# One mask instruction per eight units, or four small ones per step, in a graph-attention kernel

### What is the reference?

```python
for i in range(2):
    h  = layer_norm(x, ln1_g[i], ln1_b[i])
    xl = (h @ Wl[i] + bl[i]).reshape(n, 2, 128)
    xr = (h @ Wr[i] + br[i]).reshape(n, 2, 128)
    e  = leaky_relu(xl[src] + xr[dst], 0.2)
    score = einsum('ehd,hd->eh', e, att[i])
    ex = exp(score - segment_max(score, dst)[dst])
    alpha = ex / (segment_sum(ex, dst)[dst] + 1e-16)
    g = segment_sum(xl[src] * alpha[..., None], dst).reshape(n, 256) + gat_b[i]
    x = x + (g @ proj_W[i] + proj_b[i])
    x = x + mlp(layer_norm(x, ln2_g[i], ln2_b[i]))
return layernorm(x0 + x)
```

### Which lines change?

The mask of a step's two units is now formed one step ahead, by one `tensor_scalar` of 128x64 for each 128 edges, four in a step, each with `row_no` as its one tensor input and a column of `cyc_t` as a scalar for each partition. They stand behind the one-hots of the same step. The ring of masks shrinks from 16 units to 4. Apart from this the subtraction that forms `rest` (first remainder of the split into three bf16 parts, first layer only) moves from the end of the step to behind `base`.

```diff
-    diff = sb("diff", [P, RING * K, HW], BF16)
+    diff = sb("diff", [P, 2 * M * K, HW], BF16)
...
-            def differ(c):
-
-                o = c % 2 * HALF
-                n = min(HALF, NU - c * HALF)
-                v.tensor_tensor(diff[:, o * K:(o + n) * K, :],
-                                s["row_no"][:, :].unsqueeze(1).to_broadcast([P, n * K, HW]),
-                                row_bc(s["cyc_t"][:, c * HALF * K:(c * HALF + n) * K], HW), ALU.not_equal
-                                ).then_inc(diff_ready, 1)
+            def differ(g):
+
+                for u in of_step(g):
+                    for t in range(K):
+                        m = v.tensor_scalar(diff[:, u % (2 * M) * K + t, :], s["row_no"][:, :],
+                                            s["cyc_t"][:, u * K + t:u * K + t + 1], None, ALU.not_equal)
+                m.then_inc(diff_ready, 1)
...
-                    v.wait_ge(diff_ready, u // HALF + 1)
+                    v.wait_ge(diff_ready, i + 1)
...
-                    o = u % RING * K
+                    o = u % (2 * M) * K
...
-                for c in range(1, -(-NU // HALF)):
-                    if c * HALF in of_step(i + 1):
-                        hold(v, base_ready, -(-(c - 1) * HALF // M))
-                        differ(c)
                 if of_step(i):
                     bases(i)
+                if not last:
+                    for t in nodes(i, 16):
+                        v.wait_ge(hi_ready, t + 1)
+                        v.tensor_tensor(rest[t % 2][:, :], xrf[t % 2][:, :], split[t % 2][:, 0, :], ALU.subtract
+                                        ).then_inc(rest_ready, 1)
                 if of_step(i + 1):
                     hold(v, z_ready, (i - 1) * M + M)
                     one_hot(i + 1)
+                    hold(v, base_ready, i)
+                    differ(i + 1)
...
                 if not last:
-                    for t in nodes(i, 16):
-                        v.wait_ge(hi_ready, t + 1)
-                        v.tensor_tensor(rest[t % 2][:, :], xrf[t % 2][:, :], split[t % 2][:, 0, :], ALU.subtract
-                                        ).then_inc(rest_ready, 1)
```

More of the change, by code:

```diff
@@ L918, in edge_pass @@
         split = two("split", [3, HD], BF16)
-    HALF = RING // 2
     STEPS = NO + 7
```

### Where does the old version spend its time?

One profiled execution on the slowest core, in us unless ns is written; L12 is line 12 of the kernel. 1 busy time (PEld: TensorE's weight loads), 2 busy tenths in 40 slices (PEclk: granted clock), 3 DMA queues, 4 the chain that ended last, 5 costly groups with the idle time before them and its releaser, 6 DMA issues. The chain is left out here.

```text
span 2306.1 us, 75334 instructions
## 1 busy us (share of the span) xinstructions
PE 1818.2 (79%) x22500; PEld 1282.6 (56%) x22500; DVE 1665.1 (72%) x6686; ACT 1340.2 (58%) x3455; POOL 1598.5 (69%) x1656
## 2 busy tenths in 40 slices
PE   1557888888888888888864788888888888888884
PEld 1135666566665665665642565666656666566663
DVE  6746778777777777777754677777777777777774
ACT  2434666666666656666652456666566665666654
POOL 1577777777777777777705777777777777777750
PEclk6878999999999999999976899999999999999996
DMA  1545555555555555555504555555555554555530
GB/s 58 169 141 146 147 151 152 155 151 154 150 153 153 153 145 157 148 150 152 142 22 116 144 147 146 152 148 153 150 144 155 147 150 140 147 158 148 152 107 9
DMA packets 227668, 320.57 MB, mean 139 GB/s; under 512 B 47889, under 2 KB 157574, under 8 KB 227270
## 3 DMA queue, kind: packets, MB, share of 16 engines
q0 software_dynamic: 75072, 208.30, 34.0%
q1 hardware_dynamic: 152198, 107.47, 15.7%
HBM read 295.61 MB, written 19.99 MB: 137 GB/s over the span
## 5 line engine op out<-in xcount | busy, mean ns | idle before, releaser
L957 POOL DMA_INDIRECT rows<-table,src_t x1564 | 1551.3, 992 | 482.9 <-issue 475.2
L1074 PE MATMUL psum<-ident,rows 128*128 128x128 f32 x3128 | 529.8, 294 | 66.7 <-DMA rows<-table,src_t 66.5
L1239 ACT COPY hold_s<-psum 128x256 f32<-128x256 f32 x392 | 145.6, 371 | 742.8 <-PE psum L1058 741.2
L1168 ACT ACTIVATE lz<-psum 128x512 f32<-128x512 f32 x782 | 465.8, 596 | 77.0 <-PE psum L1077 76.6
L1143 PE MATMUL psum<-rows,wgt 128*32 128x129 f32 x6256 | 260.2, 283 | 283.2 <-DVE acc L1417 254.9
L1074 PEld LDWEIGHTS psum<-ident,rows 128*128 128x128 f32 x3128 | 351.3, 146 | 221.0 <-issue 137.9
L1417 DVE SCALAR_TENSOR_TENSOR acc<-acc,keep,psum 128x129 f32 x782 | 272.0, 348 | 277.4 <-issue 206.2
L1143 PEld LDWEIGHTS psum<-rows,wgt 128*32 128x32 f32 x6256 | 159.4, 110 | 372.4 <-issue 268.2
L1058 PE MATMUL psum<-lz,att_w 128*32 128x128 f32 x6256 | 344.0, 293 | 0.0
L1077 PE MATMUL psum<-oh,xrw 96*128 96x256 bf16 x1564 | 312.0, 281 | 0.0
L1338 DVE SCALAR_TENSOR_TENSOR base<-diff,rows 128x128 f32<-128x128 bf16 x782 | 203.4, 290 | 126.8 <-DMA rows<-table,src_t 116.9
(11 more groups left out here) (252 smaller groups left out, 2105.8 us busy)
## 6 DMA issues: line engine op xcount, KB each, us to landing
xrw<-xr_split SPq DMA_DIRECT2D x782, 48.0 KB
relb<-rel_d SPq DMA_DIRECT2D x194, 192.0 KB, 3.4
rows<-table,src_t POOLq DMA_INDIRECT x1564
xr_split<-split SPq DMA_DIRECT2D x50, 192.0 KB, 2.1
table<-row SPq DMA_DIRECT2D x50, 130.0 KB
x_mid<-x SPq DMA_DIRECT2D x25, 64.0 KB
xo<-x_mid SPq DMA_DIRECT2D x25, 64.0 KB
xo<-in_x_dram SPq DMA_DIRECT2D x24, 64.0 KB
```

Of the source, the lines that this page charges most:

```text
L957: pool.indirect_dma_start(rows[:, u % ROWS, t, :, :].rearrange("p h c -> p (h c)"), None, s["tables"][layer][0:NP, :], bass.IndirectOffset ...
L1074: pe.matmul(z[:, o:o + P], rows[:, u % ROWS, t, h, 0:D], s["ident"][:, :], is_transpose=True, start=(h == 0 and t == 0), stop=False, skip_ ...
L1168: act.activation(lz[:, u % M, :], ps[u % M][:, :], ACT.Relu).then_inc(lz_ready, 1)
```

### How fast was the old version?

| | before |
|---|---|
| median of 3 runs | 2307.41 us |
| the profiled execution, time / span | 2307.77 / 2306.1 us |
| TensorE busy | 1818.2 us (79%) |
| VectorE busy | 1665.1 us (72%), 6686 instructions |
| GpSimd busy | 1598.5 us (69%) |
| ScalarE busy | 1340.2 us (58%) |
| mean granted TensorE clock | 0.931 of full speed |
| idle time of VectorE before the accumulation, "issue" | 206.2 us |

### What happened to the run time?

The kernel needs nearly the same time, 0.22% more.

The changed kernel took 2315.83 us (median of 42 runs, 2309.22 to 2322.89) against 2310.32 us of the kernel before in as many runs beside it: a ratio of 1.0022, 95% interval [1.0015, 1.0029]. That is 0.2% slower, where 2287 us, about 1% faster, was forecast. The profiled execution has a span of 2312.5 us, 6.4 more than the 2306.1 of before.

A forecast was written before the change was run, and what follows sets the result against it. The prediction took GpSimd's gathers to set the pace in both edge passes. About half of the 65 us back, 32, less 12 for small stalls and crowded VectorE steps, gave 2287 us, range 2240 to 2335.

The forecast's parts named there:

- Gathers set the pace before: Both edge passes: GpSimd's gathers set the pace, hardly waiting for buffers; 475.2 of their 482.9 us idle is own issue.
- The big mask holds up gathers, and about half of the 65 us comes back: GpSimd's gathers: one meeting the 1.23 us mask takes 1.61 us, not 0.95; removing these masks returns about 32 us.
- 98 meetings with the big mask: Edge passes: gathers meeting the 98 big mask instructions, about 0.66 us each, make up most of the 65 us.
- The cost of a small mask, 170 ns: VectorE: 1564 small masks at 170 ns take 266 us, 145 more than before, 0.37 us in each of 392 steps.
- VectorE has room: VectorE's new masks mostly fill idle time: 206.2 us before the accumulation and 116.9 us waiting for rows.
- 12 us for crowded steps and small stalls together: Edge passes: 12 us taken off the 32 us gain for small masks stalling gathers and for crowded VectorE steps.
- The way to the other side: Idle before accumulation stays; 145 us more VectorE work meets 117 us slack: some 2340 us; chance 0.23 for over 1% slower.
- The moved subtraction changes nothing: VectorE, subtraction forming the remainder: moving it changes nothing, since its input is a step old.

### Why was the prediction wrong?

**The main cause.** A step handles two units of 256 edges. The small masks cost VectorE 0.39 us more per step of the first layer, and this engine was within 0.3 us of being the limit; so the first layer, which the gathers had paced at 5.25 us per step, is now paced by VectorE at 5.32 us. With two of the four masks left out, the same kernel took 2268.3 us, 1.9% less than the kernel before, in place of 0.2% more; with large fills, which read nothing, put in for the masks left out, it took 2356.2 us, 1.5% more than before. VectorE was busy for 4.09, 4.38 and 4.54 us per step of the first layer with two masks, with four, and with two masks and large fills, and the step took 5.08, 5.32 and 5.49 us. The gathers' gain went into a ring of rows that filled up: the last rows of the first layer lay there for 28.6 us before they were used, against 5.7 us before the change.

**Gathers set the pace before: right.** Of their 482.9 us of idle time, 475.2 were their own issue. Where VectorE could follow, in the kernel with two masks, the step shrank to 5.08 us as their stalls shrank to 33.0 us from 72.9.

**The big mask holds up gathers, and about half of the 65 us comes back: right in size, wrong in worth.** The gathers' own time fell by 28.0 us (1551.3 to 1523.3), where 32 were forecast before small stalls. That the size came out is partly luck. The prediction put nearly all of the 65 us that gathers took over 0.95 us each down to 98 meetings with the big mask. By matching each stalled gather with the VectorE instruction whose end lies 0.82 us ahead of its own end, big masks had held up 69 gathers for 42.4 us; the rest lay with other instructions, which held up more after the change. The small masks hold up gathers for 7.7 us in all.

The Trainium skill, page "SBUF — State Buffer", section "Who interferes with whom", says that VectorE and GpSimd share one pair of ports, that the second to come is blocked until the first is done, and that a VectorE instruction with two inputs in SBUF contends with a GpSimd instruction that reads SBUF. The trace agrees, with a gather of 1.61 us beside the two-input mask against 0.95 alone. The same section infers that a `tensor_tensor` does not hold up the making of DMA descriptors; for these indirect gathers the trace says otherwise, since the mask that held them was a `tensor_tensor`. That gathers read their row numbers from SBUF may be the difference; no run here separates that.

**The cost of a small mask, 170 ns: right, in part by luck.** VectorE's busy time rose by 148 us, where 145 were forecast, and four masks take 0.73 us in a row. But a straight line between the two durations that the prediction named, 156 ns for 2 elements and 290 for 128, gives some 222 ns for 64, and one mask's record is 259 ns long. It is that the records overlap, which the prediction did not say, that brings the cost down to 0.16 us.

**"VectorE has room": the step that failed.** The sum compared 145 us of new work with idle times of the whole run (206.2 before the accumulation and 116.9 for rows) and took 12 us for crowded steps and small stalls together. It should have been made per layer and against the new pace. Before the change, the first layer's step of 5.25 us held 3.99 us of VectorE work and 0.21 us of idle time before `base`, most of it waiting for rows. Of the idle time of the first layer, some 0.95 us did not go away in the three kernels in which VectorE sets the pace: 0.94 in the changed one, 0.95 with the large fills, 0.98 with the masks ahead of `base`. (In the second layer it was as low as 0.77, with the large fills.) So, as an estimate, VectorE needed 3.99 + 0.95 = 4.94 us; 0.39 more makes 5.33. That the changed kernel took 5.32 is no test of this, as the 0.95 comes from it too; the large fills are one: 4.54 us of work and the changed kernel's 0.94 make 5.48, and 5.49 was measured. The gathers without the big masks could have gone at about 5.1: four of 1.25 us with their issue are 5.0, and the changed kernel's stalls of 44.7 us are 0.11 per step; with two masks the step was 5.08. The missing term is thus 0.2 us on each of 196 steps, some 40 us, which eats the whole gain of the first layer and more. The second layer's 4.22 + 0.89 = 5.12 lies next to the gathers' pace, and that layer's gain was 4.5 us.

**The way to the other side** was named with the wrong reason. The prediction said that the register loads ahead of the accumulation might start only behind the four masks and keep their idle time, for some 2340 us. In fact the part of it put down to issue halved (206.2 to 102.6 us). With the masks moved ahead of `base`, all idle time before the accumulation went from 0.45 to 0.53 us per step, where 0.67 would have been that of the kernel before, and the kernel took 2314.8 us against 2321.8 of the kernel before beside it. So the place of the masks matters by about 0.5% (a ratio of 0.9975 against 1.0022); through what, stays open.

**The moved subtraction changes nothing: right within what can be measured.** Alone it gave a ratio of 1.0018 [1.0002, 1.0034]; the masks alone gave 1.0035 [1.0023, 1.0048], both together 1.0022 [1.0015, 1.0029]. That is not quite nothing, but its sign differs between the two kernels.

### What carries over to other kernels?

When a change speeds up the engine that sets the pace by loading another, work out what a step of the other engine costs in each stage, its busy time plus the idle time that it can't shed, and compare this with the new pace, not with the old one; idle time summed over the run hides the one stage that has none left. A deep ring between the two hides the turn as well: look at how long data lie in it from the start to the end of a stage. An instruction that blocks a neighbour for long may be worth cutting up, but sixteen small ones in place of each large one cost 2.4 times its busy time here (288.4 against 120.8 us).

### What did the runs show of the hardware?

- One `tensor_tensor` of 128x1024 takes 1233 ns, one of 128x256 a record of 412 ns, of which some 0.29 us overlap with no other record of VectorE; a `tensor_scalar` of 128x64 takes 0.16 us in a row of four, although its mean record is 259 ns long. Records of VectorE overlap, so a length is no cost: two fills of 128x128 in each step had records of 165 ns and added 0.01 us per step of the first layer to the busy time (0.03 over the whole run), two of 128x384 had 378 ns and cost far more than three times as much, 0.45 us.
- Which VectorE instruction holds up an indirect gather is not told by its own kind alone. A held gather ended 0.82 us after the instruction that held it and an undisturbed one takes 0.95, so it seems to meet what holds it some 0.13 us after its start. Taking the VectorE instruction that started last and runs 135 ns after a gather's start, and counting gathers that took over 20 ns more than 946: accumulations, with one input in PSUM, met 217 gathers of the kernel before and none of them was late (11 of 212 in the changed kernel were). One-hots (`tensor_scalar` of 96x256, one tensor input) met 109, of which 30 were late; with the single 128x256 mask right behind them they met 153, of which 124 were late. Why what stands behind should matter is open; it wasn't tried with another instruction there.
- Stalls move: by the same 0.82 us, `ge`, an instruction of the MLP of 679 ns on 512 columns with two inputs in SBUF, held up gathers for 7.1 us in the kernel before and for 16.9 in the changed one, though it is the same 50 instructions. Part of what is gained at one instruction is met at the next.
